# Second attention of a two-layer vision tower: the class token's V subtracted on VectorE, its units in a new order, and the last feed-forward's preparations in other steps

**Profile.** The page is one execution under the profiler, slowest core; times in us unless marked ns, Lnnn a source line. Parts: engine busy times, 40 slices in busy tenths (PEclk is TensorE's granted clock), DMA queues, the critical chain, the costliest instruction groups (busy, mean ns, idle before and its releaser), DMA issues. The chain is left out here.

```text
span 689.1 us, 11463 instructions
## 1 busy us (share of the span) xinstructions
PE 619.5 (90%) x3868; PEld 503.5 (73%) x3868; DVE 491.1 (71%) x1484; ACT 324.3 (47%) x747; POOL 181.3 (26%) x188
## 2 busy tenths in 40 slices
PE   1868999999869999999988999999999769999997
PEld 0426677776558999989756877877887557888785
DVE  4587887776536555545568787788777869999786
ACT  0323443442334555545425555565555626666462
POOL 2222232222405555555455211011020120030000
PEclk9968999999789999999999999999999989999999
DMA  8008600000178455454312000000000000000001
GB/s 290 15 0 278 221 2 16 16 17 32 39 243 220 131 169 165 156 170 127 116 42 68 1 1 1 1 1 3 0 2 1 0 1 1 0 17 17 30 1 61
DMA packets 33387, 46.08 MB, mean 67 GB/s; under 512 B 3858, under 2 KB 26756, under 8 KB 33208
## 3 DMA queue, kind: packets, MB, share of 16 engines
q1 hardware_dynamic: 31736, 41.23, 19.0%
q0 software_dynamic: 1600, 4.21, 1.9%
HBM read 33.80 MB, written 9.50 MB: 63 GB/s over the span
## 5 line engine op out<-in xcount | busy, mean ns | idle before, releaser
L1944 ACT ACTIVATE prob<-sx,low 128x129 f32<-128x129 f32 (+1 forms) x128 | 56.8, 446 | 42.1 <-DVE low L1767 42.1
L1438 ACT ACTIVATE hraw<-kvbank,b1t 128x324 f32<-128x324 f32 x64 | 34.1, 532 | 56.9 <-PE kvbank L230 48.6
L228 PE MATMUL vkbank<-w2h,htl 128*108 128x256 f32 x192 | 54.3, 283 | 0.0
L230 PE MATMUL vkbank<-w2h,hth 128*108 128x256 f32 x192 | 53.8, 280 | 0.0
L229 PE MATMUL vkbank<-w2l,hth 128*108 128x256 f32 x192 | 53.8, 280 | 0.0
L223 POOL TENSOR_TENSOR w1l<-w,w1h 128x2048 fp32r<-128x2048 f32 x7 | 32.3, 4615 | 69.6 <-ACT w1h L220 69.6
L1767 DVE CUSTOM_DVE_ANT_0 sx<-bank,toeplitz 128x129 f32<-128x129 f32 (+1 forms) x128 | 38.3, 356 | 16.1 <-PE bank L2050 16.1
L228 PE MATMUL kvbank<-xeh,w1l 128*128 128x324 f32 x128 | 42.9, 335 | 3.5 <-ACT hraw L1438 1.8
L2341 ACT ACTIVATE hq<-kvbank,shift 128x512 f32<-128x512 f32 x32 | 22.0, 687 | 47.1 <-PE kvbank L230 45.6
L230 PE MATMUL kvbank<-xeh,w1h 128*128 128x324 f32 x128 | 40.6, 317 | 0.0
L229 PE MATMUL kvbank<-xel,w1h 128*128 128x324 f32 x128 | 40.5, 317 | 0.0
(11 more groups left out here) (500 smaller groups left out, 1957.7 us busy)
## 6 DMA issues: line engine op xcount, KB each, us to landing
w<-in_L_ffn_W SPq DMA_DIRECT2D x16, 1024.0 KB, 8.4
xe<-expert_in SPq DMA_DIRECT2D x8, 324.0 KB
expert_in<-zrow SPq DMA_DIRECT2D x10, 256.0 KB
w<-in_x SPq DMA_DIRECT2D x2, 1024.0 KB, 7.4
xrow<-hrow SPq DMA_DIRECT2D x4, 512.0 KB
w<-in_L_ffn_w SPq DMA_DIRECT2D x2, 1024.0 KB, 8.6
out<-xrow SPq DMA_DIRECT2D x8, 256.0 KB
expert_out<-ys SPq DMA_DIRECT2D x7, 216.0 KB
```

Of the source, the lines that this page charges most:

```text
L228: nc.tensor.matmul(to, wl, xh, start=start, stop=False)
L230: return nc.tensor.matmul(to, wh, xh, start=False, stop=stop)
L1438: nc.scalar.activation(hraw[:, m % RING, :], kvbank[:, m % 2, 0:MT * MR], ACT.Gelu, bias=b1t[:, bass.ds(e * KF + m, 1)]).then_inc(s["gelu" ...
L1944: ins = nc.scalar.activation(prob[:, h, at:at + n], sx[i][:, at:at + n], ACT.Exp, bias=low[:, i, t:t + 1], scale=-1.0, accum_out=total[slo ...
```

**Timings so far.**

| | before |
|---|---|
| time, median of 3 runs (lowest, highest) | 689.1 us (688.2, 690.71) |
| time of the profiled execution | 691.01 us |
| its span | 689.1 us |
| TensorE matmul (PE) busy | 619.5 us, 90% |
| VectorE (DVE) busy | 491.1 us, 71% |
| ScalarE (ACT) busy | 324.3 us, 47% |
| GpSimd (POOL) busy | 181.3 us, 26% |
| mean granted clock of TensorE | 0.964 |

**Computes.**

```python
h = h + _L1_attn_ref(_layernorm(h), Wq, Wkv, Wo, bo, rel_emb)
h = h + _L1_ffn_ref(_layernorm(h), w1, b1, w2, b2)

def _L1_attn_ref(x, Wq, Wkv, Wo, bo, rel_emb):      # 8 heads of 64, x is 8 x 257 x 256
    q = x @ Wq
    k, v = jnp.split(x @ Wkv, 2, axis=-1)
    q, k, v = (to_heads(q) * scale, to_heads(k), to_heads(v))
    sim = jnp.einsum('bhid,bhjd->bhij', q, k) + bias  # bias from rel_emb by distance
    sim = jnp.where(causal_mask, -max, sim)
    attn = jax.nn.softmax(sim, axis=-1)
    out = jnp.einsum('bhij,bhjd->bhid', attn, v)
    return out.transpose(0, 2, 1, 3).reshape(b, n, h * d) @ Wo + bo

def _L1_ffn_ref(x, w1, b1, w2, b2):                  # 256 -> 1024 -> 256
    h = float2fix(jnp.einsum('bsd,df->bsf', x, w1) + b1, 8)
    h = float2fix(pwlin_gelu_basic(h, 8, 8), 8)
    return float2fix(jnp.einsum('bsf,fd->bsd', h, w2) + b2, 8)
```

**Patch.** Four things are done.

1. The two `pick` matmuls of each V unit go, and with them `pick`, `minus`, `och` and `ocl` and what made them. The class token's V rows are written to DRAM once and read back broadcast over 128 partitions (`vcls`, two buffers). VectorE subtracts them while it evicts a V unit, or, for the first image, in two operations behind the eviction.
2. The units come in the order q0 k0 v0 q1 v1 k1 q2 k2 q3 k3, so that both V units are even (VectorE), and some move to another step.
3. Preparations of the last feed-forward move: the statistics and the normalisation of its first 512 rows into the last image but one, their transposes to step 1 of the last image, the second 512 rows' statistics and normalisation to steps 0 and 2, the biases to images 1 and 3.
4. The low part of its first weight goes from GpSimd to VectorE, and the copies of the ones and the biases from GpSimd to ScalarE.

```diff
--- before.py
+++ after.py
@@ -191,6 +191,7 @@
...
         ybuf = nc.dram_tensor("expert_out", [SLOTS, D], F32, kind="Internal").ap()
+        class_v = nc.dram_tensor("class_v", [B, INNER], F32, kind="Internal").ap()
@@ -1610,12 +1611,10 @@
...
         oc = sb("oc", [B, INNER], scope=scope)
-        och = sb("och", [P, INNER], F32R, scope=scope)
-        ocl = sb("ocl", [P, INNER], F32R, scope=scope)
+        vcls = [sb(f"vcls_{i}", [P, INNER], scope=scope) for i in range(2)]
         oct_ = sb("oct", [P, KI, B], scope=scope)
-        minus = sb("minus", [P, B], scope=scope)
         hcb2 = xrows[1][0:B, TPB, :]
-        g = {n: sem("g_" + n) for n in "h2 h2c stat statc aggr aggrc var rstd nh minus xc xct_ps xct xctl oc_ps oc oc_zero och ocl oct_ps oct oo_ps hcb hcls".split()}
+        g = {n: sem("g_" + n) for n in "h2 h2c stat statc aggr aggrc var rstd nh xc xct_ps xct xctl oc_ps oc oc_out oct_ps oct oo_ps hcb hcls".split()}
@@ -1630,15 +1629,15 @@
...
         otl = [sb(f"otl_{i}", [P, KI, ROWS], F32R, scope=scope) for i in range(2)]
-        pick = [sb(f"pick_{i}", [P, P], F32R, scope=scope) for i in range(2)]
-        names = ("xn2 x2t_ps x2h x2l x2c pick qk_ps even_out odd_out s_ps smax p_done inv norm pt_ps pt_even pt_odd pv "
+        vcls_in = [sem(f"vcls_in{i}") for i in range(2)]
+        names = ("xn2 x2t_ps x2h x2l x2c v_less qk_ps even_out odd_out s_ps smax p_done inv norm pt_ps pt_even pt_odd pv "
...
 
-        UNIT = [("q", 0), ("k", 0), ("q", 1), ("k", 1), ("v", 0), ("v", 1), ("q", 2), ("k", 2), ("q", 3), ("k", 3)]
+        UNIT = [("q", 0), ("k", 0), ("v", 0), ("q", 1), ("v", 1), ("k", 1), ("q", 2), ("k", 2), ("q", 3), ("k", 3)]
...
         HALF = UNITS // 2
-        QK_OUT = (1, 2, 4, 5)
+        QK_OUT = (1, 3, 4, 5)
@@ -1662,17 +1661,23 @@
...
             def _(sp):
+                sp.wait_ge(g["oc"], 1)
+                sp.dma_start(class_v, oc[:, :]).then_inc(g["oc_out"], 16)
+                sp.wait_ge(g["oc_out"], 16)
+                for b in range(2):
+                    sp.dma_start(vcls[b][:, :], class_v[b].partition_broadcast(P)).then_inc(vcls_in[b], 16)
...
                     sp.dma_start(bias_in[row:row + 1, F:F + D], dram["L1_ffn_b2"].rearrange("(o n) -> o n", o=1)).then_inc(f["w_in"], 16)
+                for b in range(2, B):
+                    if b == 2:
+                        sp.wait_ge(s["v_less"], TPB)
+                    sp.wait_ge(s["even_out"], HALF * (b - 2) + V_OUT)
+                    sp.dma_start(vcls[b % 2][:, :], class_v[b].partition_broadcast(P)).then_inc(vcls_in[b % 2], 16)
...
             def _(pool):
-                def picked(slot, column):
-
-                    nc.gpsimd.tensor_copy(pick[slot][:, :], column.broadcast_to([P, P])).then_inc(s["pick"], 1)
-
@@ -1687,8 +1692,6 @@
...
                 nc.gpsimd.tensor_tensor(rstdc2[:, :], varc2[:, :], nh2[0:B, 0:1], ALU.pow).then_inc(g["rstd"], 1)
-                pool.wait_ge(g["minus"], 1)
-                picked(0, minus[:, 0:1])
@@ -1705,7 +1708,6 @@
...
                     nc.gpsimd.tensor_copy(x2l[slot][:, :, 0:1], x2ctl[:, :, bass.ds(b, 1)]).then_inc(s["x2c"], 1)
-                    picked(slot, minus[:, bass.ds(b, 1)])
                 def image(b, slot, first, last):
@@ -1716,24 +1718,19 @@
...
                     if b + 2 < B:
                         deviations(b + 4, TPB * (b + 2), TPB * (b + 3))
-                    if first:
-                        nc.gpsimd.tensor_copy(onesr[:, :], ones[:, 0:1].broadcast_to([P, W])).then_inc(f["bias"], 1)
-                        pool.wait_ge(f["w_in"], 16 * 4)
-                        nc.gpsimd.tensor_copy(biases[:, :], bias_in[:, :]).then_inc(f["b_high"], 1)
-                    if last:
+                    if b == B - 2:
...
                         deviations3(pool, 0)
+                    if last:
...
                         deviations3(pool, 1)
-                        pool.wait_ge(f["w_high"], 2)
-                        low_part(nc.gpsimd, w1[:, :, :], up_w[0], up_w[1]).then_inc(f["w_low"], 1)
@@ -1754,7 +1751,11 @@
...
                     to, of = unit_out(slot, u)
-                    nc.vector.tensor_copy(to, of).then_inc(s["even_out"], 1)
+                    if UNIT[u][0] == "v" and b:
+                        dve.wait_ge(vcls_in[slot], 16 * (b // 2 + 1))
+                        nc.vector.tensor_tensor(to, of, vcls[slot][:, :], ALU.subtract).then_inc(s["even_out"], 1)
+                    else:
+                        nc.vector.tensor_copy(to, of).then_inc(s["even_out"], 1)
@@ -1811,7 +1812,6 @@
                 nc.vector.memset(nh2[:, :], -0.5).then_inc(g["nh"], 1)
-                nc.vector.tensor_scalar(minus[:, :], ident[:, 0:B], -1.0, None, ALU.mult).then_inc(g["minus"], 1)
@@ -1833,14 +1833,9 @@
...
                 ins.then_inc(g["xctl"], 1)
-                for a in (och, ocl):
-                    nc.vector.memset(a[:, :].bitcast(F32), 0.0).then_inc(g["oc_zero"], 1)
...
                 even_unit(0, 0, 0)
-                dve.wait_ge(g["och"], 1)
-                dve.wait_ge(g["oc_zero"], 2)
-                low_part(nc.vector, oc[:, :], och[0:B, :], ocl[0:B, :]).then_inc(g["ocl"], 1)
@@ -1857,23 +1852,29 @@
                 def beside_last(c):
                     if c == 0:
-                        statistics3(dve, 0)
...
                         nc.vector.bn_aggr(mvc3[:, :], statc3[:, :]).then_inc(f["aggrc"], 1)
+                        statistics3(dve, 1)
                     elif c == 1:
-                        normalise3(dve, 0)
...
                         nc.vector.tensor_scalar(xc3[:, :], hcls[:, :], mvc3[:, 0:1], rstdc3[:, 0:1], ALU.subtract, ALU.mult).then_inc(f["xc"], 1)
-                    elif c == KI - 1:
+                    elif c == 2:
+                        normalise3(dve, 1)
+                    else:
                         rows_low3(dve, 0)
-                        normalise3(dve, 1)
+
+                def ahead_of_last(b, c):
+
+                    if b == 3 and c == 2:
...
                         low_part(nc.vector, bias_in[lows, :], biases[lows, :], biases[lows, :]).then_inc(f["bias"], 1)
-                        dve.wait_ge(f["xch"], 1)
-                        low_part(nc.vector, bank[1][:, 0:KD * B].rearrange("p (k b) -> p k b", k=KD), x3ch[:, :, :], x3cl[:, :, :]).then_inc(f["xcl"], 1)
+                    if b == B - 2 and c == 1:
+                        statistics3(dve, 0)
+                    if b == B - 2 and c == 3:
+                        normalise3(dve, 0)
                 def image(b, slot, first, last):
@@ -1881,6 +1882,11 @@
...
                         elif not last:
                             scores(b + 1, 0, False)
+                        if first and c == 0:
+                            dve.wait_ge(vcls_in[0], 16)
+                            dve.wait_ge(s["even_out"], V_OUT)
+                            for t in range(TPB):
+                                nc.vector.tensor_tensor(vrow[0][:, t, :], vrow[0][:, t, :], vcls[0][:, :], ALU.subtract).then_inc(s["v_less"], 1)
@@ -1893,6 +1899,8 @@
...
                         if c == 1 and not first:
                             residual(b - 1)
+                        if c == 0:
+                            even_unit(b, slot, 6)
@@ -1901,11 +1909,8 @@
...
                         if c == 0:
-                            even_unit(b, slot, 6)
-                            if last:
-                                even_unit(b, slot, 8)
+                            even_unit(b, slot, 8)
                         elif c == 1 and not last:
-                            even_unit(b, slot, 8)
@@ -1914,10 +1919,14 @@
...
                         if last:
+                            beside_last(c)
                             if c == KI - 1:
-                                statistics3(dve, 1)
                                 out_low(b, slot, c)
-                            beside_last(c)
+                                dve.wait_ge(f["xch"], 1)
+                                low_part(nc.vector, bank[1][:, 0:KD * B].rearrange("p (k b) -> p k b", k=KD), x3ch[:, :, :], x3cl[:, :, :]).then_inc(f["xcl"], 1)
+                                dve.wait_ge(f["w_high"], 2)
+                                low_part(nc.vector, w1[:, :, :], up_w[0], up_w[1]).then_inc(f["w_low"], 1)
+                        ahead_of_last(b, c)
@@ -1967,12 +1976,11 @@
...
                 nc.scalar.copy(oc[:, :], bank[3][0:B, :]).then_inc(g["oc"], 1)
-                act.wait_ge(g["oc_zero"], 1)
-                high(nc.scalar, bank[3][0:B, :], och[0:B, :]).then_inc(g["och"], 1)
...
                 exponents(0, 0, 0, True)
+                odd_unit(0, 0, 5)
                 def image(b, slot, first, last):
@@ -1986,22 +1994,28 @@
...
                         if c == 0:
-                            odd_unit(b, slot, 5)
+                            odd_unit(b, slot, 7)
...
                         turned_odd(b, c, first)
+                        if c == 3 and not last:
```

(38 more changed lines are left out.)

**Forecast.** The prediction took TensorE to bound the steady second attention and VectorE its end. Gains of 4 (matmuls), 5 (wait) and 1 us (clock) summed to 10, from 689.1 to 679 us, range 674 to 686.

**Effect.** Faster: a run takes 1.0% less time than it did.

The changed kernel takes 681.72 us (median of 5 runs, 680.56 to 685.15), the kernel before 690.7 us in 5 runs beside it. The ratio is 0.9899, with a 95% interval of 0.988 to 0.9919: 1.0% faster, about 7 us. The profiled execution took 685.15 us, its span 683.3 us; it is the slowest of the five, with a mean granted clock of 0.965, where the three fastest have 0.970 to 0.974.

A forecast was written before the change was run, and what follows sets the result against it.

The forecast's parts named there:

- forecast gain of 10 us: Whole kernel: 4 us from removed matmuls, 5 from the end wait, 1 from the clock; 689.1 to 679 us.
- TensorE sets the pace of the attention: Steady second attention: TensorE sets the pace, busy 19.66 of 20 us, VectorE 15.12.
- 4 of 7.4 us kept from the removed matmuls: Second attention: 32 pick matmuls of 0.23 us leave TensorE's path; 4 us kept, as some steps turn to VectorE.
- a term that the forecast put at nothing: First image: the subtraction costs VectorE 1.4 us, the bookkeeping that leaves it about as much.
- The preparations lie free in other steps: Normalisation (5.54 us) and biases (1.48 us) leave VectorE's last stretch; the sum holds no cost for them elsewhere.
- 5 us from the wait: End of second attention: of TensorE's 6.34 us wait about 1.2 remain, for residual and block's change; 5 us go.
- 1 us of clock: Matmuls after the gap take 0.63 us, elsewhere 0.40; with a short gap about 1 us of clock loss may go.
- The forecast's strongest way to slower: VectorE limits every step, scores waiting for its late eviction; 2 us lost on each of seven images, 698 us.

**Why the prediction was right in its time, and wrong in some of its steps.**

The main cause of the 1.0% is two gains and one loss. The last feed-forward starts sooner behind the attention, because TensorE's wait ahead of it fell from 6.34 to 1.20 us: 5.1 us. And TensorE lost 32 matmuls from the second attention. With as many put back into the changed kernel, the attention from its first to its last scores took 4.84 us more, and the whole gain was gone (690.31 us, ratio 1.0023; 1.5 us of that are a longer stretch at half clock behind the attention). Against these stand 2.7 us that the moved preparations cost inside the attention: it took 182.56 us with the subtraction and the order alone and 185.30 us with the preparations too. The new order by itself took about 0.6, so that 1.5 of the 4.84 us are left against the 186.79 us of before.

- **Time.** 679 us with a range of 674 to 686 was forecast, 681.72 us was measured. The forecast gain of 10 us was too large beside the 7 us that the ratio of 0.9899 gives. The range, and not the sum, took up two losses that the sum had at nothing: 2.7 us for the moved work and 1.65 us for a slower last projection.
- **TensorE sets the pace of the attention: held.** When as many matmuls were put back, a steady image took 0.7 us more, about three quarters of the 0.92 us that they issue in.
- **4 of 7.4 us kept from the removed matmuls: nearly held in size, and not for the reason given.** With the subtraction and the new order alone the attention was 4.2 us shorter. About 0.7 us of that is a V unit that now lies ahead of the first scores in place of a shorter one, which leaves 3.5; the whole program gained 2.8 us (ratio 0.9959). The reason given was that some steps turn to VectorE. But TensorE's waits in the steady images did not grow: from 403 to 500 us, outside the step with the biases, they were 3.0 us in all, 3.3 before. The new order with as much TensorE work as before took 24.14 us an image instead of 23.95, with waits no longer than before (2.9 us); what these 0.2 us are made of was not tested. The first image, for which VectorE subtracts in two operations of its own, a term that the forecast put at nothing, took 24.3 us instead of 24.6. But its last step, in part at half clock before and not now, was 1.1 us shorter, and no run separates the two.
- **The preparations lie free in other steps: this step failed.** The sum had no term for them, since VectorE was busy 15 of 20 us. But TensorE's scores and transposes wait for VectorE in a fixed order. Work put between two of its operations moves all that follow, unless VectorE would have stood idle there. The biases' low part of 1.48 us made its step 7.24 us instead of 5.60; with that operation cut to one column the step took 5.86. The statistics of the first rows in the last image but one, 1.76 us, cost 1.1 us in their step (6.48 us against 5.36 without them): VectorE had waited only 0.34 us for TensorE there. The normalisation of the same rows, 1.37 us, cost less than 0.1 us in the step that follows (5.60 us against 5.53), because VectorE had waited 1.12 us at that place. So what a moved operation cost hung on the place. VectorE's timeline at the two places without the moved work (the subtraction and the order alone), and then the normalisation in the changed kernel:

```profile
515.18 0.29 DVE L1773 CUSTOM_DVE_ANT_0 sx<-bank,toeplitz 128x129 f32<-128x129 f32 x1 [0.34 <-PE bank L2051]
...
526.07 0.29 DVE L1773 CUSTOM_DVE_ANT_0 sx<-bank,toeplitz 128x129 f32<-128x129 f32 x1 [1.12 <-PE bank L2051]
```

```profile
528.54 1.37 DVE L1572 TENSOR_SCALAR wq<-xrow,mv,rstd 128x256 f32<-128x256 f32 x4
529.83 0.28 DVE L1768 CUSTOM_DVE_ANT_0 sx<-bank,toeplitz 128x129 f32<-128x129 f32 x1
```

A third loss is TensorE's own work. Its eight transposes of the normalised rows were moved ahead of the last scores, and their step took 6.99 us against 6.12. The place that they left became a longer wait (2.28 us, where there had been 0.62 and 1.47 around them), so the stretch from the last scores to the projection shrank by only 0.2 us. One move gave back: without its copies of the ones and the biases GpSimd was done with its next addition before VectorE's scalings began, and a step of image 1 took 5.60 us instead of 6.51. Together that is the 2.7 us.
- **5 us from the wait: held.** 6.34 became 1.20 us, and the forecast was "about 1.2". The weight's low part took 2.28 us on VectorE, beside the projection (2.4 estimated). The normalisation, 5.54 us for four operations at the end, took 1.38 us where it lies now, and the difference was not VectorE's own work, as the forecast took it, but time beside GpSimd. In the kernel before, the first of the four started 0.12 us behind a GpSimd operation of 4.54 us, took 4.58 us and ended 0.15 us behind it; the other three took 0.40 us each, as all four do in the changed kernel. The Trainium skill, "SBUF — State Buffer", section "Who interferes with whom", says that VectorE in a two-port mode and GpSimd lock each other out of a shared pair of ports, and that whoever issues first holds it for the whole instruction; the trace agrees, in that one operation of VectorE's lasted until GpSimd's had ended. GpSimd's operation in the kernel before, and the normalisation in the changed one:

```profile
551.67 4.54 POOL L223 TENSOR_TENSOR w2l<-w,w2h 128x2048 fp32r<-128x2048 f32 x1
```

```profile
546.05 1.38 DVE L1572 TENSOR_SCALAR wq<-xrow,mv,rstd 128x256 f32<-128x256 f32 x4
```

- **1 us of clock: this step failed, by place.** The first matmuls of the last feed-forward did run at full clock, and it took 1.9 us less. But the clock fell to half in the last image instead, behind three waits of TensorE (2.28, 1.11 and 1.18 us), and the projection took 4.61 instead of 2.96 us. The two nearly cancel. The windows show it: 0.50 from 552 to 554 us in the changed kernel, where before that stretch had 1.00 and 558 to 562 us had 0.50. First the changed kernel, then the kernel before:

```profile
550.00:552.00 2.00, 1.56 (x9) 1.59 (x10) 2.00 (x3) 1.28 (x2) 0.00 (x0) 0.75 0.00 0
552.00:554.00 2.00, 2.00 (x12) 2.00 (x11) 0.57 (x1) 0.00 (x0) 0.00 (x0) 0.50 0.00 0
```

```profile
552.00:554.00 2.00, 1.79 (x16) 1.59 (x15) 2.00 (x1) 0.00 (x0) 2.00 (x1) 1.00 0.00 0
558.00:560.00 2.00, 0.00 (x0) 0.00 (x0) 1.62 (x3) 0.00 (x0) 0.00 (x0) 0.50 0.00 0
560.00:562.00 2.00, 1.87 (x5) 1.51 (x6) 0.00 (x0) 0.00 (x0) 0.00 (x0) 0.50 0.00 0
```

These are the three waits in the changed kernel (TensorE's timeline):

```profile
545.39 0.65 PE L2088 MATMUL bank<-pt,vrow 128*64 128x256 f32 x4 [2.28 <-ACT pt L1962]
...
548.39 0.65 PE L2088 MATMUL bank<-pt,vrow 128*64 128x256 f32 x4 [1.11 <-DVE pt L1789]
...
550.44 0.36 PE L229 MATMUL bank<-w1h,otl 128*128 128x256 f32 x1 [1.18 <-DVE otl L1793]
```

Filling these waits with matmuls whose result is overwritten kept the clock at 1.00 and brought the projection to 3.14 us; it shortened this profile by 1.7 us. The Trainium skill, "TensorE: Matmul & The Clock Gate", section "What's actually happening", says that the engine's clock is set by how busy it has been; the runs with filled waits agree.

That the change brought this fall about is not shown, however. With the subtraction and the order alone TensorE's waits there were those of the kernel before (0.62, 1.47, 0.58 and 1.18 us, against 0.63, 1.47, 0.58 and 1.18), and yet the clock was at half from about 546 to 550 us and the projection took 4.60 us, where in the kernel before it stayed at 1.00.

The clock also explains much of why the parts do not add up. The preparations alone gained nothing (688.11 us, ratio 0.9989): of the 6.5 us that they took from the wait and the last feed-forward, 3.8 came back in the attention and 2.9 between the last scores and the projection's end, where the clock was at half from 550 to 558 us and the projection took 5.45 us. With the waits filled they gained 0.5% (686.18 us, ratio 0.9952). Times the 0.9959 of the subtraction and the order that makes 0.9911, near the 0.9882 (0.9856 to 0.9908) of the changed kernel with its waits filled. A further part is that the subtraction and the order alone met the low clock twice: their projection took 4.60 us, and the last feed-forward 129.45 instead of 127.05 us. And about 1.1 us lie in the attention, where the preparations cost 3.8 us in the old order and 2.7 in the new: taking the copies from GpSimd made a step of image 1 0.9 us shorter in the new order, and no shorter in the old (5.58 us, its start at half clock, against 5.36). The changed kernel and the one with the biases' low part cut to one column differ only in that operation of image 3, and they were at half clock for different lengths in their last image (projection 4.61 and 5.36 us). Why a given execution falls earlier or later was not settled, and about 1.5 us of any single profile here hang on it.

The forecast's strongest way to slower, VectorE as the limit of every step (698 us), did not come. The steps in which TensorE's wait grew were those into which single operations were moved.

**What to carry to other kernels.**

An engine that is busy three quarters of the time may still have no free place in a fixed order of steps, if the limiting engine waits for its next result: ask of each moved operation which result it delays, and price it in full, less the time that the engine itself waits in the trace at that very point. Work of the limiting engine that is moved out of a stretch with waits can cost its time where it goes and leave only a longer wait behind. A wait that is taken out at the end of a stage is worth what it says, but see where the clock's low stretch goes, for it may only move. And two changes measured one by one need not add up, if the clock falls at another place in each.

**What the runs showed of the hardware that was not expected.**

In the last image the granted clock fell to 0.50 behind waits of 2.28, 1.11 and 1.18 us with short work between them; behind waits of 0.6 to 1.5 us it fell in one kernel and stayed at 1.00 in another. Seventeen matmuls of no use to the result, laid into three such waits, made the profiled execution shorter: by 2.9 us from the first scores on for the preparations alone (331.74 against 334.65 us), and by 1.7 us for the changed kernel (325.48 against 327.22 us).

GpSimd held up VectorE in two places: an operation of 0.40 us took 4.58 us beside a GpSimd operation of 4.54 us, and a scaling of about 0.35 us took 1.37 us beside a GpSimd addition of 1.33 us.
